# Cross attention: probabilities and values in fp32 with the value columns stationary in four 32-column strips, row sums by GpSimd

## The chip, the cores and the metric

The kernel runs on all 8 cores of one Trainium2 chip, one sample of the batch to a core, with no traffic between cores. The metric is the device time of the slowest core in microseconds (us), over several runs of the program.

## What is computed

A block of a Perceiver model: cross attention of 128 latents to 2048 context tokens, self attention over the latents, a mixture-of-experts attention and a feed-forward layer. The change touches the first alone:

```python
q = split_heads(layernorm(x) @ Wq + bq)      # 16 heads of 32
k = split_heads(context @ Wk + bk)           # 2048 keys
v = split_heads(context @ Wv + bv)
logits = where(mask, q @ k.T / sqrt(32), -inf)
x = x + merge_heads(softmax(logits) @ v) @ Wo + bo
```

All tensors are float32. For each sample x is 128 x 512 and the context 2048 x 512.

## The kernel before

The program is five blocks one after the other, each with one instruction stream per engine; at the end of a block all engines meet. `cross_attention` is the first block. Every engine there walks the same hand-written list of items, `cross_order()`, and issues its part of each item; semaphores tie the parts together. The order of the items is thus the order of work in each engine's queue.

Keys, queries, values and probabilities are each held as two bf16 parts, high and low, so that a product takes three (or, for the values, four half-empty) bf16 matmuls instead of one fp32 matmul. The context is turned into its two parts once (`context`), and then:

- `k_half`, `k`, `v_half`, `v`: TensorE projects 512 keys of a group of four heads, in two halves of 24 matmuls of 128 columns (values) or 6 of 512 columns (keys). ScalarE copies the high part out of PSUM, VectorE subtracts it for the low part (`k_split`, `v_split`). The key parts go to lanes by DMA (`ship`).
- `score`: one matmul of 512 columns, whose row maximum VectorE takes (L777); `peak` and `lanes` put the maximum into the query lanes.
- `turn`: four matmuls give the scaled, shifted logits of 512 keys transposed, keys on partitions and latents in columns. ScalarE takes the exponential twice, in fp32 to `probs` (L729) and in bf16 to `pT` (L731).
- `low`: VectorE subtracts the two for the low part (L791); four of these are GpSimd's (L585), and for the last heads VectorE also makes the high part (L790).
- `values`: TensorE holds 128 x 128 of `pT` stationary and moves the value columns of one head, 33 or 65 of them (32 low, 32 high, a column of ones for the row sum), 8 matmuls for 512 keys (L644). The result has latents on partitions.
- `gather`: VectorE takes the reciprocal of the row sum and scales and adds the parts (L811 to L813); `heads` transposes four heads (L232) and ScalarE copies them (L738); `out` multiplies by Wo in fp32 (L698).

The main loop runs over head h and step k = 0 to 3 (512 keys a step). For h below 10 a step holds one `score` for head h+2, one `turn` for head h, half a projection of a later group of heads and one `values` of two steps before. In h = 10 and 11 a step has two scores, so that all scores are done by h = 12; the projections end with step 1 of h = 11. In h = 12 to 15 turns, exponentials, low parts, values and three `out` are left.

Weights of the later blocks come as 1 MB pieces from `WeightStream`: SyncE loads them, ScalarE makes the high part (L182), VectorE or GpSimd the low part (L193), by the list `self.by`. The first four pieces are loaded during cross attention, once the projections are done with the context's memory, and there the item `ahead` lets GpSimd make both parts of the first two pieces (`stream.high(pool, ...)`, `stream.low(pool, ...)`). The other loads start with the block of `segment_attention`, which follows.

## Time and profile before

| what | us |
|---|---|
| three runs | 430.24, 432.58, 432.65 (median 432.58) |
| the profiled execution: first to last instruction on its slowest core (core 6) | 429.6 |
| spans of the 8 cores in that execution | 419.0 to 429.6 |
| cross attention's block on core 6 | 0 to 198.1 |
| self attention over latents (segment attention) | 198.1 to 235.6 |
| expert attention and feed-forward | 235.6 to 429.6 |

Busy over the span: TensorE 336.0 us (78%), VectorE 328.3 (76%), ScalarE 215.4 (50%), GpSimd 182.0 (42%). The mean granted TensorE clock of the cores is 0.884 to 0.898 of full speed (2.4 GHz). All numbers of this document are in us from the start of the span of core 6; a matmul's shown duration includes its way through the array, so the price of one in a row of them is the distance of their starts.

### The profile page before, as it was taken

The page shows a single profiled execution, that of the slowest core. Times are in us where ns is not written, and L with a number is a line of the kernel's source. Part 1 is how long each engine was busy: PE and PEld are TensorE (multiplying, and loading weights), DVE is VectorE, ACT ScalarE, POOL GpSimd, SP SyncE. Part 2 cuts the span into 40 slices and gives each one's busy share as a digit, 9 for nine tenths or more (in the row PEclk, how much of TensorE's full clock was granted, in tenths as well). Part 3 has the DMA queues.
Part 4 walks back from the last instruction along what each step waited for, and adds up shares of the span by engine and source line. Part 5 has one row for each costly group of instructions (what it writes and reads, how often), then busy time and mean ns, then how long its engine had stood idle before and what let it go on. Part 6 is the DMA issues. An engine that isn't in the chain of part 4 may idle for free. (4 is left out here: it accounts for less than half of the span.)

```text
span 429.6 us, 7526 instructions; the slowest of 8 cores (419.0 to 429.6 us)
## 1 busy us (share of the span) xinstructions
PE 336.0 (78%) x2999; PEld 222.2 (52%) x3024; DVE 328.3 (76%) x464; ACT 215.4 (50%) x285; POOL 182.0 (42%) x90
## 2 busy tenths in 40 slices
PE   4775999999999873277980990895979997995972
PEld 4334848957957752153840440662435554543962
DVE  0755488799899999974530499699999999757686
ACT  2734177677777563173550260476347776662450
POOL 5036000050000239604371064379166999775340
PEclk9798899999999975586996796699789999997998
DMA  7999013133203156002999999557549999400000
GB/s 154 289 272 205 13 30 91 34 122 95 50 10 96 48 169 223 0 2 58 335 328 345 308 179 345 235 195 265 201 134 334 337 343 346 194 0 0 2 2 24
DMA packets 16644, 68.89 MB, mean 160 GB/s; under 512 B 3916, under 2 KB 4300, under 8 KB 10210
## 3 DMA queue, kind: packets, MB, share of 16 engines
q1 hardware_dynamic: 15698, 67.94, 50.9%
q0 software_dynamic: 912, 0.48, 0.6%
q8 instruction: 24, 0.39, 0.4%
q14 instruction: 10, 0.08, 0.1%
HBM read 61.37 MB, written 0.26 MB: 143 GB/s over the span
## 5 line engine op out<-in xcount | busy, mean ns | idle before, releaser
L193 POOL TENSOR_TENSOR halves<-raw,halves 128x2048 bf16<-128x2048 f32 x20 | 93.1, 4666 | 67.1 <-ACT halves L182 67.1
L182 ACT CAST halves<-raw 128x2048 bf16<-128x2048 f32 x32 | 60.5, 1900 | 17.0 <-PE ma_psY L55 6.5
L729 ACT ACTIVATE xa_probs<-xa_psT 128x512 f32<-128x512 f32 x64 | 38.3, 598 | 42.9 <-PE xa_psT L628 42.0
L791 DVE TENSOR_TENSOR xa_pT<-xa_probs,xa_pT 128x512 bf16<-128x512 f32 x60 | 53.4, 893 | 0.4 <-ACT xa_pT L731 0.2
L193 POOL TENSOR_TENSOR halves<-context,halves 128x2048 bf16<-128x2048 f32 x9 | 44.8, 4982 | 7.5 <-ACT halves L182 7.2
L777 DVE TENSOR_REDUCE xa_row_max<-xa_psS 128x1 f32<-128x512 f32 x64 | 42.9, 685 | 5.4 <-PE xa_psS L616 4.6
L53 PE MATMUL xa_psP<-halves,context 128*128 128x128 bf16 x256 | 46.2, 224 | 0.0
L54 PE MATMUL xa_psP<-halves,context 128*128 128x128 bf16 x256 | 46.1, 224 | 0.0
L55 PE MATMUL xa_psP<-halves,context 128*128 128x128 bf16 x256 | 46.0, 223 | 0.0
L644 PE MATMUL xa_psO<-xa_v_parts,xa_pT 128*128 128x65 bf16 (+1 forms) x512 | 26.2, 192 | 18.3 <-DVE xa_pT L791 15.3
L644 PEld LDWEIGHTS xa_psO<-xa_v_parts,xa_pT 128*128 128x128 bf16 x512 | 22.7, 101 | 28.8 <-issue 14.3
L193 DVE TENSOR_TENSOR halves<-raw,halves 128x2048 bf16<-128x2048 f32 x12 | 35.3, 2938 | 1.1 <-ACT halves L182 1.1
L731 ACT ACTIVATE xa_pT<-xa_psT 128x512 bf16<-128x512 f32 x60 | 35.7, 595 | 0.0
L53 PE MATMUL ma_psV<-halves,ma_xT_parts 128*128 128x512 bf16 x60 | 24.8, 413 | 8.3 <-DVE ma_weighted L1199 5.4
L616 PE MATMUL xa_psS<-xa_k_lanes,xa_q_lanes 97*128 97x512 bf16 x64 | 24.3, 390 | 9.0 <-DMA xa_q_lanes<-xa_q_lo 4.9
L562 POOL DMA_DIRECT2D xa_q_lanes<-xa_q_hi x16 | 8.5, 537 | 51.8 <-DVE xa_q_lo L797 51.8
L585 POOL TENSOR_TENSOR xa_pT<-xa_probs,xa_pT 128x512 bf16<-128x512 f32 x4 | 5.3, 1333 | 57.1 <-ACT xa_pT L731 57.1
L182 ACT CAST halves<-context 128x2048 bf16<-128x2048 f32 x14 | 26.5, 1898 | 5.8 <-PEq L418 3.2
L53 PE MATMUL xa_psP<-context,halves 128*128 128x512 bf16 x56 | 22.0, 392 | 8.7 <-DVE context L771 8.7
L628 PE MATMUL xa_psT<-xa_q_lanes,xa_k_lanes 99*128 99x128 bf16 x256 | 26.8, 231 | 0.0
L54 PEld LDWEIGHTS xa_psP<-halves,context 128*128 128x128 bf16 x256 | 25.7, 100 | 1.1 <-issue 0.3
L54 PE MATMUL ma_psV<-halves,ma_xT_parts 128*128 128x512 bf16 x62 | 25.6, 413 | 0.4 <-issue 0.2
(249 smaller groups left out, 870.9 us busy)
## 6 DMA issues: line engine op xcount, KB each, us to landing
raw<-in_stream SPq DMA_DIRECT2D x32, 1024.0 KB, 10.2
context<-in_stream SPq DMA_DIRECT2D x16, 1024.0 KB, 9.3
xa_k_lanes<-xa_k_hi SPq DMA_DIRECT2D x64, 64.0 KB, 2.0
xa_k_lanes<-in_ctx SPq DMA_DIRECT2D x4, 512.0 KB, 9.9
xa_v_parts<-in_ctx SPq DMA_DIRECT2D x4, 512.0 KB, 11.8
xa_k_lanes<-xa_k_lo SPq DMA_DIRECT2D x32, 64.0 KB, 2.2
xa_wqo<-in_xattn_wq SPq DMA_DIRECT2D x1, 1024.0 KB, 18.3
xa_wqo<-in_xattn_wo SPq DMA_DIRECT2D x1, 1024.0 KB, 6.6
```

Of the source, the lines that this page charges most:

```text
L53: nc.tensor.matmul(out, left_hi[c], right_hi[c], start=(first and c == 0), stop=False)
L54: nc.tensor.matmul(out, left_hi[c], right_lo[c], start=False, stop=False)
L55: ins = nc.tensor.matmul(out, left_lo[c], right_hi[c], start=False, stop=(last and c == n - 1))
L182: (self.nc.scalar.copy(hi, raw) if by == "act" else self.nc.gpsimd.tensor_scalar(hi, raw, 1.0, None, ALU.mult)).then_inc(self.high_done, 1)
L193: engine.tensor_tensor(lo, self.raw[i % self.slots], hi, ALU.subtract).then_inc(self.low_done[by], 1)
L616: nc.tensor.matmul(out[:], q_lanes[0:MASK_LANE + 1, a, :], k_lanes[0:MASK_LANE + 1, a % (2 * HG), BLOCK * k:BLOCK * (k + 1)], start=True, ...
L628: ins = nc.tensor.matmul(out[:, i * P:(i + 1) * P], k_lanes[0:LANES, a % (2 * HG), kt * P:(kt + 1) * P], q_lanes[0:LANES, a, :], start=Tru ...
L644: ins = nc.tensor.matmul(to, left, right, start=(first and m == 0), stop=(last and m == 1))
L729: ins = nc.scalar.activation(probs[:, k, :], src, ACT.Exp, scale=DH ** -0.5)
L731: ins = nc.scalar.activation(block_of(0, k), src, ACT.Exp, scale=DH ** -0.5)
L777: nc.vector.tensor_reduce(row_max[:, a % 2, k:k + 1], src, AX.X, ALU.max).then_inc(s.sem_drained["S", "dve"], 1)
L791: nc.vector.tensor_tensor(block_of(1, k), probs[:, k, :], block_of(0, k), ALU.subtract).then_inc(s.sem_low["dve"], 1)
```

## The change

The exponential is taken once, in fp32, into one of two buffers of `probs`. The values are kept in fp32, in one part. `values` becomes four fp32 matmuls for 512 keys: strip i of the array (32 columns, PSUM partitions 32i to 32i+31) holds 32 value columns of one head and 128 keys, and the fp32 probabilities of these keys move, 128 columns; the strips sum four different quarters of the keys. For the row sums GpSimd adds up the four 512-key blocks of a head (three additions), and `sums` multiplies the result by ones in the same four strips; for the last two heads TensorE sums the four blocks itself (16 matmuls). `gather` is one copy of 256 columns out of PSUM, `combine` one fp32 matmul that adds the four strips and puts the head into its 32 rows, `heads` a reciprocal of 128 x 128 and a product on VectorE and, on ScalarE, the addition of the bias. The result has the layout that `out` wants, without a transpose. `v_split`, `low`, the second exponential and the low part of the values are gone. The first stream piece's parts are made by ScalarE and VectorE in head 15 (`ahead`, 0), the second piece's high part by ScalarE at the end (`ahead`, 1), and its low part by GpSimd in the next block.

```diff
-        self.by = ["dve" if (kind == "w2" and n % 2) or (kind != "w2" and i >= first and i % 2 == 0) or (kind, n) in (("out", 0), ("qk", 3)) else "pool"
+        self.by = ["dve" if (kind == "w2" and n % 2) or (kind != "w2" and i >= first and i % 2 == 0) or (kind, n) in (("qkv", 0), ("out", 0), ("qk", 3)) else "pool"
...
     def split(what, n, part):
-        yield what + "_split", n, part
-        if what == "k" and part % 2:
-            yield "ship", n, part // 2
+        if what == "k":
+            yield "k_split", n, part
+            if part % 2:
+                yield "ship", n, part // 2
+    def combine(h):
+        yield "combine", h, 0
+        if h % HG == HG - 1:
+            yield "heads", h // HG, 0
...
             yield "turn", h, k
-            if h or k:
-                yield "low", h - (k == 0), (k - 1) % KC
...
             if k == 2 and 0 <= (g := h - HG * (G - 1)) < G - 1:
                 yield "out", g, 0
+            if h == H - 1 and k == 3:
+                yield "ahead", 0, 0
             n, second = divmod(KC * h + k, 2)
             if n < len(fill):
                 what, *which = fill[n]
                 yield (what, *which) if second else (what + "_half", *which)
+            if k == 2 and h:
+                yield from combine(h - 1)
             if k >= 2:
                 yield "values", h, k - 2
             elif h:
                 yield "values", h - 1, k + 2
                 if k == 1:
+                    yield "sums", h - 1, 0
                     yield "gather", h - 1, 0
             if k == 1 and h == 3:
                 yield "queries", 1, 0
-            if k == 3 and h and h % HG == 0:
-                yield "heads", h // HG - 1, 0
-    yield "low", H - 1, KC - 1
     yield "values", H - 1, 2
     yield "values", H - 1, 3
+    yield "sums", H - 1, 0
     yield "gather", H - 1, 0
-    yield "ahead", 0, 0
-    yield "heads", G - 1, 0
+    yield from combine(H - 1)
+    yield "ahead", 1, 0
     yield "out", G - 1, 0
...
-                elif kind == "low":
-                    if low_by(a, k) == "pool":
-                        pool.wait_ge(*s.drained("turn", a, k))
-                        nc.gpsimd.tensor_tensor(block_of(1, k), probs[:, k, :], block_of(0, k), ALU.subtract).then_inc(s.sem_low["pool"], 1)
-                elif kind == "ahead":
-                    for i in range(2):
-                        stream.high(pool, i + 1, None, "pool")
-                        stream.low(pool, "pool", i + 1)
+                elif kind == "turn" and k and a < UNPOOLED:
+                    pool.wait_ge(*s.drained("turn", a, k))
+                    if k == 1 and a >= 2:
+                        pool.wait_ge(*s.full("values", a - 2, 0))
+                    acc = sums[:, a % 2, :]
+                    ins = nc.gpsimd.tensor_tensor(acc, probs[:, a % 2, 0, :] if k == 1 else acc, probs[:, a % 2, k, :], ALU.add)
+                    link.now(ins) if k < KC - 1 else ins.then_inc(summed, 1)
...
         def _(pe):
                     if a % HG == 0:
                         pe.wait_ge(*s.drained("v", a // HG, k))
-                    if a == HG * G // 2 and k == 0:
-                        pe.wait_ge(ones_ready, 1)
-                    pe.wait_ge(*s.low(a, k))
-                    for kt in range(4 * k, 4 * k + 4):
-                        first, last = kt == 0, kt == KT - 1
-                        both = (pT_parts[0][:, kt, :], v_parts[:, a // HG, kt, a % HG, :], psO[:, 0:2 * DH + 1])
-                        low = (pT_parts[1][:, kt, :], v_parts[:, a // HG, kt, a % HG, DH:], psO[:, DH:2 * DH + 1])
-                        for m, (left, right, to) in enumerate((low, both) if last else (both, low)):
-                            ins = nc.tensor.matmul(to, left, right, start=(first and m == 0), stop=(last and m == 1))
-                    if k == 3:
-                        ins.then_inc(s.sem_full["O"], 1)
+                    if k == 0 and a and a % HG == 0:
+                        pe.wait_ge(scaled, a // HG)
+                    pe.wait_ge(*s.drained("turn", a, k))
+                    for i in range(HG):
+                        nc.tensor.matmul(psO[i * DH:(i + 1) * DH, 0:P], v[:, a // HG, HG * k + i, a % HG * DH:(a % HG + 1) * DH],
+                                         probs[:, a % 2, k, i * P:(i + 1) * P], start=(k == 0), stop=(k == KC - 1))
+                elif kind == "sums":
+                    parts_of = [sums[:, a % 2, :]] if a < UNPOOLED else [probs[:, a % 2, b, :] for b in range(KC)]
+                    if a < UNPOOLED:
+                        pe.wait_ge(summed, a + 1)
+                    for n, y in enumerate(parts_of):
+                        for i in range(HG):
+                            ins = nc.tensor.matmul(psO[i * DH:(i + 1) * DH, P:2 * P], ones[:], y[:, i * P:(i + 1) * P], start=(n == 0), stop=(n == len(parts_of) - 1))
+                    ins.then_inc(s.sem_full["O"], 1)
+                elif kind == "combine":
+                    if a == 0:
+                        pe.wait_ge(stacked, HG)
+                    pe.wait_ge(*s.drained("values", a, 0))
+                    rows = slice(a % HG * DH, (a % HG + 1) * DH)
+                    nc.tensor.matmul(psO[rows, 2 * P:4 * P], collect[:], partial[:, a % 2, :], start=True, stop=True).then_inc(collected, 1)
...
-                elif kind == "heads":
-                    out = bank(*item)
-                    if a == G - 1:
-                        pe.wait_ge(*s.drained("score", H - 1, KC - 1))
-                        keep_clock(nc, psum["S"][s.bank("score", H - 1, KC - 1)], identity[:], 2)
-                    pe.wait_ge(*s.drained("values", HG * a + HG - 1, 0))
-                    turn(nc, out, o_tokens[:, a * P:(a + 1) * P], identity[:]).then_inc(s.sem_full["T"], 1)
                 elif kind == "out":
                     if a == G - 1:
-                        keep_clock(nc, psum["S"][s.bank("score", H - 1, KC - 1)], identity[:], 1)
-                    pe.wait_ge(*s.drained("heads", a, 0))
+                        pe.wait_ge(*s.drained("score", H - 1, KC - 1))
+                        keep_clock(nc, psum["S"][s.bank("score", H - 1, KC - 1)], identity[:], 3)
+                    pe.wait_ge(headed, a + 1)
                     ins = nc.tensor.matmul(psum["P"][s.bank("out", 0, 0)][:], oT[:, a, :], wqo[:, a, :], start=(a == 0), stop=(a == G - 1))
...
-                    if a:
-                        act.wait_ge(*s.low(a - 1, k))
-                    ins = nc.scalar.activation(probs[:, k, :], src, ACT.Exp, scale=DH ** -0.5)
-                    if not dve_high(a, k):
-                        ins = nc.scalar.activation(block_of(0, k), src, ACT.Exp, scale=DH ** -0.5)
-                    ins.then_inc(s.sem_drained["T", "act"], 1)
+                    if a >= 2 and k == 0:
+                        act.wait_ge(*s.full("values", a - 2, 0))
+                    nc.scalar.activation(probs[:, a % 2, k, :], src, ACT.Exp, scale=DH ** -0.5).then_inc(s.sem_drained["T", "act"], 1)
                 elif kind == "heads":
-                    act.wait_ge(*s.full(*item))
-                    nc.scalar.copy(oT[:, a, :], src[:, 0:P]).then_inc(s.sem_drained["T", "act"], 1)
+                    if a == 0:
+                        act.wait_ge(row_in, 32)
+                    act.wait_ge(scaled, a + 1)
+                    nc.scalar.activation(oT[:, a, :], scales[:, 1, :], ACT.Identity, bias=bv_col[:, a:a + 1]).then_inc(headed, 1)
...
                 elif kind == "v":
                     act.wait_ge(*s.full(*item))
-                    nc.scalar.copy(v_parts[:, a, 4 * k:4 * k + 4, :, HIGH], src.rearrange("p (k h d) -> p k h d", h=HG, d=DH)).then_inc(s.sem_high["P"], 1)
+                    nc.scalar.copy(v[:, a, 4 * k:4 * k + 4, :], src.rearrange("p (k n) -> p k n", n=P)).then_inc(s.sem_drained["P", "act"], 1)
+                elif kind == "ahead":
+                    stream.high(act, a + 1, None)
...
         def _(dve):
             link = Link(dve, link_sem)
+            dve.wait_ge(ident_done, 1)
+            for i in range(HG):
+                nc.vector.tensor_copy(collect[i * DH:(i + 1) * DH, :], identity[i * DH:(i + 1) * DH, i * DH:(i + 1) * DH]).then_inc(stacked, 1)
...
-                elif kind == "v_split":
-                    hi, out = (v_parts[:, a, 4 * k:4 * k + 4, :, p] for p in (HIGH, LOW))
-                    dve.wait_ge(*s.high(kind[0], a, k))
-                    nc.vector.tensor_tensor(out, bank_of(kind[0], a, k).rearrange("p (k h d) -> p k h d", h=HG, d=DH), hi, ALU.subtract).then_inc(s.sem_drained["P", "dve"], 1)
                 elif kind == "gather":
-                    cols = slice(a * DH, (a + 1) * DH)
                     dve.wait_ge(*s.full("values", a, 0))
-                    if a == 0:
-                        dve.wait_ge(row_in, 32)
-                    link.now(nc.vector.reciprocal(inv_sum[:, a:a + 1], psO[:, 2 * DH:2 * DH + 1]))
-                    link.now(nc.vector.scalar_tensor_tensor(o_part[:, a % 2, :], psO[:, LOW], inv_sum[:, a:a + 1], bv_row[:, cols], ALU.mult, ALU.add))
-                    nc.vector.scalar_tensor_tensor(o_tokens[:, cols], psO[:, HIGH], inv_sum[:, a:a + 1], o_part[:, a % 2, :], ALU.mult, ALU.add)\
-                        .then_inc(s.sem_drained["O", "dve"], 1)
+                    if a >= 2:
+                        dve.wait_ge(collected, a - 1)
+                    nc.vector.tensor_copy(partial[:, a % 2, :], psO[:, 0:2 * P]).then_inc(s.sem_drained["O", "dve"], 1)
+                elif kind == "heads":
+                    dve.wait_ge(collected, HG * (a + 1))
+                    if a:
+                        dve.wait_ge(headed, a)
+                    link.now(nc.vector.reciprocal(scales[:, 0, :], psO[:, 3 * P:4 * P]))
+                    nc.vector.tensor_tensor(scales[:, 1, :], psO[:, 2 * P:3 * P], scales[:, 0, :], ALU.mult).then_inc(scaled, 1)
+                elif kind == "ahead":
+                    stream.low(dve, "dve", a + 1)
                 elif kind == "out" and a == 0:
+                    dve.wait_ge(row_in, 32)
                     nc.vector.tensor_tensor(x, x, bo_row[:], ALU.add).then_inc(biased, 1)
```

Of the rest, the strips' sums, the two probability buffers and the small tiles are new buffers, the bias bv is loaded as a column, and the loads of the first projections' weights use the probability buffers.

## Rows read from the trace of the kernel before

**Rows 1.** Windows: length, busy us (instructions) per engine, TensorE clock, DMA share, GB/s.

```profile
61.00:140.00 79.00, 78.54 (x1092) 60.48 (x1098) 70.80 (x157) 56.31 (x108) 7.64 (x13) 1.00 0.28 72
140.00:160.00 20.00, 16.17 (x246) 13.41 (x245) 18.29 (x40) 12.23 (x26) 5.07 (x5) 0.91 0.37 100
160.00:180.00 20.00, 5.18 (x50) 3.08 (x50) 19.89 (x10) 4.36 (x9) 18.69 (x4) 0.50 0.40 135
180.00:198.10 18.10, 13.93 (x150) 9.00 (x147) 11.74 (x28) 9.23 (x18) 0.00 (x0) 0.71 0.00 1
```

**Rows 2.** Timeline of SyncE's queue after cross attention: start, us, engine, line.

```profile
199.42 7.12 SPq L171 DMA_DIRECT2D raw<-in_stream  x9
...
235.65 11.77 SPq L171 DMA_DIRECT2D raw<-in_stream  x4
```

**Rows 3.** Timeline of TensorE, 142 to 156: a half projection, values, score, turn.

```profile
142.28 0.22 PE L53 MATMUL xa_psP<-halves,context 128*128 128x128 bf16 x1
...
143.56 0.22 PE L55 MATMUL xa_psP<-halves,context 128*128 128x128 bf16 x1
143.62 0.38 PE L644 MATMUL xa_psO<-xa_v_parts,xa_pT 128*128 128x65 bf16 x8
143.84 0.38 PE L616 MATMUL xa_psS<-xa_k_lanes,xa_q_lanes 97*128 97x512 bf16 x1
144.06 0.39 PE L628 MATMUL xa_psT<-xa_q_lanes,xa_k_lanes 99*128 99x128 bf16 x4
```

**Rows 4.** Timeline of VectorE: the first instruction of `gather` for heads 11 and 15.

```profile
163.06 0.15 DVE L811 RECIPROCAL xa_inv_sum<-xa_psO 128x1 f32<-128x1 f32 x1
...
193.31 0.17 DVE L811 RECIPROCAL xa_inv_sum<-xa_psO 128x1 f32<-128x1 f32 x1 [0.62 <-PE xa_psO L644]
```

**Rows 5.** Timeline, 168 to 215: GpSimd and VectorE together, and VectorE alone.

```profile
164.40 4.51 POOL L193 TENSOR_TENSOR halves<-context,halves 128x2048 bf16<-128x2048 f32 x1
164.90 4.55 DVE L791 TENSOR_TENSOR xa_pT<-xa_probs,xa_pT 128x512 bf16<-128x512 f32 x1
...
180.74 0.68 DVE L791 TENSOR_TENSOR xa_pT<-xa_probs,xa_pT 128x512 bf16<-128x512 f32 x1
```

**Rows 6.** Timeline and one line's summary of TensorE: fp32 matmuls, some with few rows.

```profile
185.39 1.08 PE L698 MATMUL xa_psP<-xa_wqo,xa_oT 128*128 128x512 f32 x2
...
212.28 1.60 PE L912 MATMUL sa_scores<-sa_kT,sa_qT 32*128 32x64 f32 x16
...
217.62 1.89 PE L926 MATMUL sa_bank<-sa_v,sa_pT 128*128 128x64 f32 x16
...
277.07 0.38 PE L55 MATMUL ma_psV<-halves,ma_xT_parts 128*128 128x512 bf16 x1
277.38 3.50 PE L1124 MATMUL ma_quad<-ma_qkT 64*128 64x128 f32 x32
280.80 0.39 PE L53 MATMUL ma_psV<-halves,ma_xT_parts 128*128 128x512 bf16 x1
...
L1124 PE MATMUL ma_quad<-ma_qkT x32: 272/272/373, 277.4 to 280.6; 64*128 64x128 f32 x32
```

**Rows 7.** Groups by line, shapes apart: xcount | busy us, mean ns | idle before.

```profile
L791 DVE TENSOR_TENSOR xa_pT<-xa_probs,xa_pT 128x512 bf16<-128x512 f32 x60 | 53.4, 893 | 0.4 <-ACT xa_pT L731 0.2
L729 ACT ACTIVATE xa_probs<-xa_psT 128x512 f32<-128x512 f32 x64 | 38.3, 598 | 42.9 <-PE xa_psT L628 42.0
L585 POOL TENSOR_TENSOR xa_pT<-xa_probs,xa_pT 128x512 bf16<-128x512 f32 x4 | 5.3, 1333 | 57.1 <-ACT xa_pT L731 57.1
L811 DVE RECIPROCAL xa_inv_sum<-xa_psO 128x1 f32<-128x1 f32 x16 | 2.7, 167 | 5.6 <-PE xa_psO L644 5.4
L1212 DVE RECIPROCAL ma_sigmoid<-ma_left 128x256 f32<-128x256 f32 x1 | 1.8, 1752 | 0.0
```

**Rows 8.** Timeline, 168 to 215: the end of cross attention.

```profile
194.94 2.08 PE L698 MATMUL xa_psP<-xa_wqo,xa_oT 128*128 128x512 f32 x2
197.05 0.69 DVE L820 TENSOR_TENSOR x_tokens<-x_tokens,xa_psP 128x512 f32<-128x512 f32 x1 [3.00 <-PE xa_psP L698]
```

More of the change, by code:

```diff
@@ L242 @@
 HURRY = H - HG - 2
-def low_by(a, k):
-    return "pool" if HURRY <= a < HURRY + 2 and k % 2 == 0 else "dve"
+UNPOOLED = H - 2
 def cross_order():
@@ L395, in high @@
         return self.sem_high[self.pool(*item)], self.high_n[item]
-    def low(self, a, k):
-        by, n = self.low_n[a, k]
-        return self.sem_low[by], n
     def drained(self, *item):
```

57 lines of the change are left out of this document (18 added, 39 removed).

## The prediction, made before the changed kernel was run

> **What bounds the kernel now.** I read the windows of the profile first. From 61 to 140 (heads 0 to 9) TensorE is busy for 78.54 of 79.00 us at full clock, while VectorE has 8 us to spare; from 140 to 160 (heads 10 and 11) both are nearly full; from 160 to 180 TensorE works 5.18 of 20 us and falls to a granted clock of 0.50, the 1.2 GHz level, and VectorE and GpSimd are shown busy all the time, VectorE with 10 instructions only [rows 1].
>
> Then the timelines. One step of the first stretch is on TensorE: half a projection, 142.28 to 143.62, 1.34 us; `values` 0.22; `score` 0.22; `turn` 0.22 by the same kind of distance, together 2.0 us, and forty such steps are the 80 us up to 140 [rows 3]. So TensorE's own instructions are the bound there, and only they. In the stretch from 160 the timeline shows why nothing moves: a GpSimd subtraction of 128x2048 runs for 4.51 us from 164.40, and a VectorE subtraction issued at 164.90, which takes 0.68 alone, takes 4.55 and ends with it [rows 5]. These GpSimd instructions are the two stream pieces of `ahead`; four of them fill 18.69 of the 20 us [rows 1].
>
> After cross attention, the loads of the stream start at 199.42 and the next block at 235.65, as SyncE's queue gets through them at the DMA's pace [rows 2]. What is ahead of this (the low part of the second stream piece, now GpSimd's in that block) is hidden by it, and so is a delay of some 2 us that it causes VectorE there; if that cover were gone it would cost those 2 us. The end of cross attention therefore moves the whole end, us for us, and I sum up to 198.1.
>
> **Prices.** An fp32 matmul of 512 columns costs 0.86 us: two in 1.08 with a way through the array of about 0.22 [rows 6]. That is four times the 0.22 of bf16 [rows 3], so 128 moving fp32 columns cost 0.215 and are recorded as two pieces of 0.107. A new `values` block is four of these, against 0.22 now. One after the other they cost 0.86; all four strips at once 0.22. No row has strips side by side in columns. The nearest have few rows: L912 (32 rows, one change of strip in 16 records) takes 1.60 where L926, the same number of records on the full array, takes 1.89; L1124 (64 rows, one change in 32 records, the first to the last start 3.2 us) would take 31 x 0.107 = 3.3 without overlap [rows 6]. So a change of strip gives back about one record, 0.1 us, or a little more. That is what comes out if matmuls start in order: the second record of a matmul must wait for the first in its own strip, and the next strip's first record starts beside it. With a change at every matmul, each hides one of its two records: 4 x 0.107 = 0.43 a block. I take 0.43, as both rows fit it, and keep 0.22 and 0.86 for the range.
>
> Going in and out costs too. Before L1124 the last 512-column matmul starts at 277.07 and is through by 277.29, the first of the group starts at 277.38; its last record starts at 280.6, is through by 280.71, and the next matmul comes at 280.80: 0.09 each way, where full-array neighbours stand without a gap [rows 3, 6]. Each `values` block stands between full-array work, so I add 0.18 (bounds 0 and 0.3): 0.61 against 0.22, plus 0.39. The Trainium skill, page "TensorEngine Tiling (Array Packing)", section "Tiling Modes", says that a change of tiling mode drains the engine; this trace agrees, with its 0.09 each way.
>
> `sums` is four such matmuls behind the last block of its head, 0.43, and for heads 14 and 15 sixteen, 1.72. `combine` moves 256 fp32 columns, 0.43, in one strip; beside the values of other strips I let it hide 0.2.
>
> `heads` on VectorE: a reciprocal took 0.17 for 1 column and 1.75 for 256 [rows 7], so 128 columns take some 0.96; with `combine` 0.43, the product 0.25 and handovers `values` of heads 4, 8 and 12, which now wait for it, hold TensorE for some 1.5 us after their `combine`. Behind them in the queue is all of TensorE's work.
>
> **Part by part.** First stretch, forty steps: values 40 x 0.39 = +15.6, ten sums and ten combines 20 x 0.43 = +8.6, two stalls +3.0: +27.2. The work taken from VectorE (64 low parts at 0.69 when alone, 16 of the values, 53.4 us with the blocked ones for the first kind [rows 7]) and from ScalarE (60 second exponentials near 0.6) lies beside TensorE and gives nothing here.
>
> Second stretch, eight steps, 20 us now: TensorE would need 6 half projections (8.0), 16 scores (3.5), 8 turns (1.8), lanes 0.2, 8 values (4.9), 2 sums and combines (1.7): 20.1. VectorE, freed of its low parts, no longer holds it. Change 0.
>
> Third stretch, from 160 to the last `gather` at 193.31 [rows 4], 33.3 us: 16 turns 3.5, 18 values 11.0, sums 3 x 0.43 + 2 x 1.72 = 4.7, combines 1.7, three `out` 2.6, one stall 1.5: 25.0, as the two stream pieces are not GpSimd's any more. An exponential of 0.6 a step stays below the 1.5 of TensorE [rows 7]. Change -8.3. If GpSimd's additions (three a head at about 1.33 [rows 7], 4.0 in all, against 6 us a head here) were late, `sums` would wait; there is room for that.
>
> End: now 4.4 us from 193.31 to the end of the last addition [rows 4, 8]. After: copy 0.4, combine 0.43, reciprocal and product 1.2, ScalarE 0.3, `out` 0.86 at full clock, addition 0.69, handovers 0.6: 4.5. The first piece's parts, 1.9 on ScalarE and 2.3 on VectorE behind head 15's last exponential, can hold the last `gather` for 1 us. Change +1. ScalarE's high part of the second piece ends with the addition.
>
> What GpSimd's 42 additions do to VectorE: by [rows 5] they hold up an instruction that reads two operands in SBUF, for up to 1.3 us; VectorE has the room, two steps between `peak` and `lanes`. The start (0 to 61) loses four or so subtractions off the path: 0.
>
> Sum: 27.2 + 0 - 8.3 + 1 - 3 (16 combines x 0.2) = +17 us. The profiled execution's 429.6 is its span; the median of the runs is 3.0 above it, the lowest 0.6. I put the sum on the median: 432.6 + 17 = 449.6, rounded to **449 us**. With the bounds of the switch (0 to 0.3 over 66 blocks, -12 to +8) the case reaches from 438 to 458.
>
> **Rivals.**
> (a) All four strips run at once, the switch stays. A block costs 0.40, a sum 0.22: first stretch 7.2 + 6.5 + 3 = +16.7, second -2.1, third -8.3 - 3.8 - 0.6 - 1.7 = -14.4, end +1, combines -3: -2, or 431. L912's gain of 0.29 at one change, more than one record of 0.107, speaks for it; L1124's 0.1 against. The Trainium skill, "TensorE: Matmul & The Clock Gate", section "Part 3: Packing small matmuls — row/col tiling", has tiles start 4 ns apart and three column tiles run 2.38 times as fast; by that alone this is the case. The same section has matmuls start strictly in order, which for two records in one strip gives my 0.43; no run here shows either yet.
> (b) Faster: as (a), with no gap at the switch, as weights of 32 columns load in less time than those of 128. Minus 0.18 x 66 = -12 more: -14, or 419. The place is every `values`; it decides from the point where a block costs under about 0.35 us, as there the 8 us and more of the third stretch outweigh the rest. Speaking for it: the third stretch's gain, which is sure; against: both gaps in [rows 6].
> (c) The strips do not overlap at all: a block 1.04, a sum 0.86. First stretch 32.8 + 12.9 + 3 = +48.7, second +4.3, third +4.1, end +1: 491. Against it: L912 and L1124 both beat their serial price.
> (d) The row sums are GpSimd's bound: if an addition took 2.5 us, 7.5 a head, heads 12 and 13 would wait some 1.5 us each and the first stretch, 10 us a head, not at all: +3 on any case.
>
> **How the numbers follow.** Forecast 0.42, (a) 0.20, (b) 0.25, (c) 0.10, (d) or something else 0.03. This kernel's runs tell a change from none at about 1%, 4.3 us: 428.3 to 436.9. Faster: (b) and the low end of (a), 0.28. Slower: forecast, (c), (d) and little of (a), 0.54. Within: 0.18. The range takes in (b) from 418 on and the forecast's upper bound, rounded to 462; outside stay (c) and the lower half of (b), about 0.2. Both signs hold much, so: the likeliest case alone is 438 to 458.
>
> **What would show it.** Starts of consecutive `values` records: 0.05 apart on average says the forecast, 0.03 (a) or (b), 0.107 (c). The distance from the last full-array matmul to the first of a block, and out of it, shows the switch. A step in the first stretch should be 2.4 us and a head 10.3; the stretch of heads 12 to 15 about 25 without any 4 us VectorE instruction; TensorE idle for 1.5 us before `values` of heads 4, 8, 12; the blocks after cross attention as long as now. The prediction is wrong in its main step if a `values` block with its gaps takes under 0.4 us or over 0.9, and in its cover if the stretch from the stream loads to the next block is no longer 36 us.

## The result, and the profile after

The changed kernel takes **440.69 us** (median of 4 runs, 438.92 to 443.51); the kernel before took 432.62 beside it (430.24 to 432.73). The ratio is 1.0226, 95% interval 1.0179 to 1.0273: slower by 8.1 us, and the interval leaves open whether by more than 2%. The forecast was 449 within 418 to 462. Some executions of a program run in a slower state, in which the cores of a die get a lower TensorE clock and the time is some per cent longer; the medians and ranges here leave them out.

From the page of the changed kernel, its busy times and one of its groups by line (busy us, mean ns | idle before, who ended it); its slowest core is core 0, with a span of 437.1 us:

```profile
PE 361.6 (83%) x3228; PEld 221.8 (51%) x3228; DVE 285.5 (65%) x365; ACT 191.4 (44%) x227; POOL 212.0 (49%) x124
...
L565 POOL TENSOR_TENSOR xa_sums<-xa_sums,xa_probs 128x512 f32<-128x512 f32 x28 | 35.5, 1266 | 36.8 <-ACT xa_probs L706 36.7
```

L616 is now `values`, L565 an addition of row sums on GpSimd, L624 `sums`, L631 `combine`, L781, L786 and L787 copy, reciprocal and product of `gather` and `heads`. Windows of the same columns as [rows 1]. Heads 0 to 9, which lay at 61 to 140, now fill the first two, heads 10 and 11 (140 to 160 before) the third, and head 12 (160 to 180 before) the fourth:

```profile
57.00:136.00 79.00, 75.51 (x960) 48.68 (x959) 39.24 (x70) 30.24 (x56) 34.39 (x35) 0.98 0.21 55
136.00:158.00 22.00, 20.27 (x258) 12.71 (x255) 14.60 (x27) 8.46 (x16) 7.72 (x7) 1.00 0.28 67
158.00:174.00 16.00, 15.44 (x232) 10.84 (x229) 11.21 (x25) 7.32 (x15) 7.62 (x6) 1.00 0.28 82
174.00:182.00 8.00, 6.42 (x62) 3.04 (x60) 2.13 (x4) 3.04 (x6) 4.02 (x4) 0.73 0.96 279
```

In the first stretch TensorE is still the bound, but no longer without holes (75.51 of 79 us), and heads 0 to 9 take some 101 us instead of 79. VectorE has fallen to some half of its time, which TensorE does not feel there. In heads 10 and 11 TensorE works 15.44 of 16 us, where it worked 16.17 of 20 and VectorE 18.29. The stretch with TensorE at 5.18 of 20 us is gone: in its place TensorE works 6.42 of 8, at a lower mean clock (0.73).

**One step.** Timeline of TensorE, 102.5 to 112.1 (start, us): values, score, turn, half a projection; the second `values` here ends a head and has `sums` behind it, and at 109.07 a `combine` goes out together with a `values` block.

```profile
102.50 0.40 PE L592 MATMUL xa_psS<-xa_k_lanes,xa_q_lanes 97*128 97x512 bf16 x1
102.74 0.39 PE L604 MATMUL xa_psT<-xa_q_lanes,xa_k_lanes 99*128 99x128 bf16 x4
...
104.05 0.38 PE L55 MATMUL xa_psP<-context,halves 128*128 128x512 bf16 x1
104.36 0.43 PE L616 MATMUL xa_psO<-xa_probs,xa_v 128*32 128x128 f32 x8
104.71 0.39 PE L592 MATMUL xa_psS<-xa_k_lanes,xa_q_lanes 97*128 97x512 bf16 x1
...
106.61 0.43 PE L616 MATMUL xa_psO<-xa_probs,xa_v 128*32 128x128 f32 x8
106.85 0.40 PE L624 MATMUL xa_psO<-xa_sums,xa_ones 128*32 128x128 f32 x8
107.19 0.39 PE L592 MATMUL xa_psS<-xa_k_lanes,xa_q_lanes 97*128 97x512 bf16 x1
...
109.07 0.40 PE L631 MATMUL xa_psO<-xa_partial,xa_collect 128*32 128x256 f32 x1
...
109.84 0.39 PE L592 MATMUL xa_psS<-xa_k_lanes,xa_q_lanes 97*128 97x512 bf16 x1
...
112.09 0.39 PE L592 MATMUL xa_psS<-xa_k_lanes,xa_q_lanes 97*128 97x512 bf16 x1
```

The step with half a projection of the values, like the one in [rows 3], is 2.25 us (109.84 to 112.09) against 2.0; one with half a projection of the keys is 2.21 (102.50 to 104.71). From a `values` block to the next instruction it is 0.35 against 0.22; ahead of it the matmul before starts at 104.05 and is through after 0.215, at 104.27, and the block starts at 104.36: 0.09. `sums` adds 0.24 (106.61 to 106.85). `combine` and a block together take 0.77 (109.07 to 109.84), so `combine` adds 0.42. The fine windows of that first block (at 104.36) show how its records lie (columns: TensorE, its weight loads):

```profile
104.34:104.38 0.04, 0.03 (x4) 0.03 (x4) 1.00 0.01 0
...
104.42:104.46 0.04, 0.04 (x4) 0.04 (x8) 1.00 0.00 0
104.46:104.50 0.04, 0.04 (x6) 0.04 (x7) 1.00 0.00 0
104.50:104.54 0.04, 0.04 (x8) 0.01 (x2) 1.00 0.00 0
```

Four records are in the array in the first window and in those up to 104.46, two more by 104.50 and all eight by 104.54: the first four start together, and the other four some 0.1 us later. This is neither 0.05 between neighbours, which the forecast had, nor 0.107: all four strips run at once, and each takes its two records one after the other.

**The waits.** TensorE's waits from 57 to 205 on the slowest core (total us, times, longest):

```profile
PE xa_psO L616 <- DVE xa_scales L787: 5.0, 3, 1.7
PE xa_psO L631 <- DVE xa_partial L781: 3.4, 2, 3.1
PE xa_psO L624 <- POOL xa_sums L565: 2.2, 2, 1.8
```

The first row is the three stalls ahead of `values` of heads 4, 8 and 12, which were forecast with 1.5 each. The second of them in the timeline of all engines:

```profile
137.84 0.62 PE L631 MATMUL xa_psO<-xa_partial,xa_collect 128*32 128x256 f32 x2
...
138.50 0.96 DVE L786 RECIPROCAL xa_scales<-xa_psO 128x128 f32<-128x128 f32 x1 [0.68 <-PE xa_psO L631]
...
140.19 0.42 PE L616 MATMUL xa_psO<-xa_probs,xa_v 128*32 128x128 f32 x8 [1.73 <-DVE xa_scales L787]
```

The third row was not forecast. It is GpSimd's queue, in the timeline from 84:

```profile
84.86 1.08 POOL L544 DMA_DIRECT2D xa_q_lanes<-xa_q_hi  x2 [3.92 <-DVE xa_q_lo L772]
...
91.22 2.62 POOL L565 TENSOR_TENSOR xa_sums<-xa_sums,xa_probs 128x512 f32<-128x512 f32 x2
...
93.89 0.43 PE L624 MATMUL xa_psO<-xa_sums,xa_ones 128*32 128x128 f32 x8 [1.82 <-POOL xa_sums L565]
```

Twelve DMAs of the second `queries` take GpSimd 6.4 us to issue (84.86 to 91.22). Two additions of head 3 stand behind them in the queue, and TensorE waits 1.82 for them. On some cores a second loss follows. Windows in head 4 (the column before the DMA share is the granted clock) on the slowest core, and then the second of them on core 4, whose span is 431.1:

```profile
98.00:100.00 2.00, 1.61 (x15) 0.84 (x16) 0.83 (x3) 0.94 (x2) 0.00 (x0) 0.79 0.47 114
100.00:102.00 2.00, 2.00 (x9) 0.53 (x11) 1.41 (x3) 0.06 (x1) 1.26 (x1) 0.50 0.30 76
```

```profile
100.00:102.00 2.00, 2.00 (x20) 0.90 (x19) 1.97 (x4) 1.21 (x2) 1.27 (x1) 1.00 0.30 76
```

The wait of 1.82 and the stall of 1.68 lie 4.5 us apart (their ends at 93.89 and 98.39). On cores 0, 3, 6 and 7 TensorE's clock then fell to the 1.2 GHz level, and head 4 took 12.78 to 12.93 us between gathers; on the other four, with the same two waits, it took 11.27.

The end, all engines, where the second row of the waits has its 3.1:

```profile
194.81 1.06 PE L624 MATMUL xa_psO<-xa_probs,xa_ones 128*32 128x128 f32 x32
196.33 2.29 DVE L193 TENSOR_TENSOR halves<-context,halves 128x2048 bf16<-128x2048 f32 x1 [3.67 <-ACT halves L182]
198.54 0.42 DVE L781 COPY xa_partial<-xa_psO 128x256 f32<-128x256 f32 x1
...
201.88 2.08 PE L676 MATMUL xa_psP<-xa_wqo,xa_oT 128*128 128x512 f32 x2 [0.23 <-ACT xa_oT L714]
...
205.06 0.33 SPq L1393 DMA_DIRECT2D wsel<-in_wsel  x1
```

The last sums are through at 195.87 (194.81 + 1.06). The copy of the last `gather` comes at 198.54, as VectorE has the low part of the first stream piece ahead of it, and that waits for ScalarE's cast. By then TensorE is at 1.2 GHz and `out` takes 2.08, as it did before [rows 8]. The next part of the program starts at 205.06.

**Where the time went.** By the first `gather` instruction of each head (L781 now, [rows 4] before), core 0 after against core 6 before: up to head 0 61.66 against 66.89; heads 0 to 9 take 96.00 against 74.92; heads 9 to 11 15.70 against 21.25; head 12 7.16 against 17.03; heads 12 to 15 18.02 against 13.22; from there to the next part of the program 6.52 against 4.79; the rest 232.0 against 231.5. That is -5.2 + 21.1 - 5.6 - 9.9 + 4.8 + 1.7 + 0.5 = +7.4, of the two spans' 7.5. The 5.2 at the start are not put down to the change: the first `gather` comes at 63.0 to 67.5 on the eight cores of the kernel before (median 66.0), its median is 62.6 in this run, and in the experiments below with the changed kernel's start it is between 64.2 and 67.3. So this execution started early by chance, and its span hides some of what the change costs behind the first `gather`.

### The profile page after: what moved, and what is told of

Its sections match the earlier page's. It is cut to its first block and busy times, and to the rows that moved or that the text cites. A ratio compares the mean times of both kernels' runs of the same rounds, so it can differ in the third digit from the quotient of the medians.

```text
span 437.1 us, 7846 instructions; the slowest of 8 cores (429.3 to 437.1 us)
## 1 busy us (share of the span) xinstructions
PE 361.6 (83%) x3228; PEld 221.8 (51%) x3228; DVE 285.5 (65%) x365; ACT 191.4 (44%) x227; POOL 212.0 (49%) x124
## 5 line engine op out<-in xcount | busy, mean ns | idle before, releaser
L565 POOL TENSOR_TENSOR xa_sums<-xa_sums,xa_probs 128x512 f32<-128x512 f32 x28 | 35.5, 1266 | 36.8 <-ACT xa_probs L706 36.7
L53 PE MATMUL xa_psP<-halves,context 128*128 128x128 bf16 x256 | 44.3, 219 | 0.0
L193 POOL TENSOR_TENSOR halves<-context,halves 128x2048 bf16<-128x2048 f32 x8 | 40.3, 5042 | 8.2 <-ACT halves L182 8.2
L55 PE MATMUL xa_psP<-halves,context 128*128 128x128 bf16 x256 | 44.2, 219 | 0.0
L54 PE MATMUL xa_psP<-halves,context 128*128 128x128 bf16 x256 | 44.2, 219 | 0.0
L565 POOL TENSOR_TENSOR xa_sums<-xa_probs 128x512 f32<-128x512 f32 x14 | 17.8, 1270 | 47.4 <-ACT xa_probs L706 47.4
L616 PE MATMUL xa_psO<-xa_probs,xa_v 128*32 128x128 f32 x512 | 32.7, 292 | 5.1 <-DVE xa_scales L787 5.0
L53 PE MATMUL ma_psV<-halves,ma_xT_parts 128*128 128x512 bf16 x64 | 26.6, 415 | 8.3 <-DVE ma_weighted L1175 5.3
L53 PE MATMUL xa_psP<-context,halves 128*128 128x512 bf16 x64 | 25.7, 402 | 7.7 <-DVE context L752 7.7
L182 ACT CAST halves<-context 128x2048 bf16<-128x2048 f32 x16 | 30.3, 1897 | 4.0 <-PE ma_psY L55 2.5
L781 DVE COPY xa_partial<-xa_psO 128x256 f32<-128x256 f32 x16 | 6.8, 424 | 32.1 <-PE xa_psO L624 32.1
L55 PE MATMUL ma_psV<-halves,ma_xT_parts 128*128 128x512 bf16 x64 | 26.8, 418 | 0.0
L54 PE MATMUL ma_psV<-halves,ma_xT_parts 128*128 128x512 bf16 x64 | 26.6, 415 | 0.0
L53 PE MATMUL ma_psY<-halves,ma_gatedT 128*128 128x512 bf16 x64 | 24.3, 380 | 2.0 <-DVE ma_gatedT L1249 2.0
L55 PE MATMUL xa_psP<-context,halves 128*128 128x512 bf16 x64 | 25.7, 402 | 0.0
```

What stands on the lines that cost most here:

```text
L53: nc.tensor.matmul(out, left_hi[c], right_hi[c], start=(first and c == 0), stop=False)
L54: nc.tensor.matmul(out, left_hi[c], right_lo[c], start=False, stop=False)
L55: ins = nc.tensor.matmul(out, left_lo[c], right_hi[c], start=False, stop=(last and c == n - 1))
L182: (self.nc.scalar.copy(hi, raw) if by == "act" else self.nc.gpsimd.tensor_scalar(hi, raw, 1.0, None, ALU.mult)).then_inc(self.high_done, 1)
L193: engine.tensor_tensor(lo, self.raw[i % self.slots], hi, ALU.subtract).then_inc(self.low_done[by], 1)
L565: ins = nc.gpsimd.tensor_tensor(acc, probs[:, a % 2, 0, :] if k == 1 else acc, probs[:, a % 2, k, :], ALU.add)
```

## The experiments

Theory A, formed on the trace: strips run beside one another, each with its own two records in order, so a block costs 0.107 us times the records of its fullest strip, and a visit to the strips some 0.2 beside that; the change loses that, three stalls, the GpSimd queue and the held last `gather`, and gains what GpSimd's stream pieces cost. Rival B: what TensorE pays for a block is the change of tile and a fixed time, not the records of the fullest strip. Of the gain, the rival is that it comes from VectorE's lighter work and not from the two pieces.

**1. One strip for all matmuls of a block.** All four matmuls of a `values` block go to strip k, the number of the step. Each strip then holds the sum of one step, and `combine` adds the four strips to the same result.

```
- psO[i * DH:(i + 1) * DH, 0:P] ... start=(k == 0), stop=(k == KC - 1)
+ psO[k * DH:(k + 1) * DH, 0:P] ... start=(i == 0), stop=(i == HG - 1)
```

> The changed kernel with all four matmuls of a values block in one strip (the strip is the step's number, so four strips are still used in turn, one per block). Theory A, strips run at the same time however their records are ordered: a block grows from 0.25 to 0.86 us, its 8 records start 0.107 apart, 64 blocks cost some 35 us more: about 475 us. Theory B, the rule of the prediction (only neighbouring records of different strips overlap): the same here, 0.86 a block. Theory C, the small moving size and not the strips makes the block short: no change, 441 us.

472.22 us, ratio 1.0976 (1.0852 to 1.1100). Timeline of TensorE, core 4:

```profile
112.83 1.03 PE L616 MATMUL xa_psO<-xa_probs,xa_v 128*32 128x128 f32 x8 [1.58 <-DVE xa_scales L787]
113.79 0.39 PE L592 MATMUL xa_psS<-xa_k_lanes,xa_q_lanes 97*128 97x512 bf16 x1
```

The block is 0.96 to the next instruction, eight records of 0.107 and 0.10. With the same sizes in one strip the block is 0.61 longer, so what makes it short is the strips' running beside one another.

**2. Two strips at a time.** As before, with the block's four matmuls on two strips.

```
+ j = 2 * (k % 2) + i % 2
+ psO[j * DH:(j + 1) * DH, 0:P] ... start=(k < 2 and i < 2), stop=(k >= 2 and i >= 2)
```

> The changed kernel with the four matmuls of a values block in two strips, alternating (the two strips change with the step). Theory A (all strips at once): two rounds of 0.215, a block 0.43 us, plus 0.2 a block and 12 us in all: about 453 us. Theory B (in order, each change of strip hides one record): two alternating strips do as well as four, no change, 441 us.

451.70 us, ratio 1.0499 (1.0397 to 1.0601).

```profile
112.05 0.63 PE L617 MATMUL xa_psO<-xa_probs,xa_v 128*32 128x128 f32 x8
112.61 0.39 PE L592 MATMUL xa_psS<-xa_k_lanes,xa_q_lanes 97*128 97x512 bf16 x1
```

0.56. The three kernels give 0.96, 0.56 and 0.35: 8, 4 and 2 records in the fullest strip. The steps between them, 0.40 and 0.21, are 4 and 2 times about 0.1, and what is left is 0.10 to 0.14 for the way out. A holds, and B, which has no place for the number of records, falls; the forecast's rule, one of two records hidden at each change of strip, would have given 0.43 and the way out, for four strips as for two.

**3. The kernel before, with its stream pieces off GpSimd alone.** No strips. ScalarE does the high parts and VectorE one low part after the last head.

```
+ if h == H - 1 and k == 3:
+     yield "ahead", 0, 0
...
- yield "ahead", 0, 0
+ yield "ahead", 1, 0
...
-     for i in range(2):
-         stream.high(pool, i + 1, None, "pool")
-         stream.low(pool, "pool", i + 1)
...
+ elif kind == "ahead":                  # ScalarE
+     stream.high(act, a + 1, None)
...
+ elif kind == "ahead" and a == 1:       # VectorE
+     stream.low(dve, "dve", 2)
```

> The kernel before with one part of the change alone: the first stream piece is made by ScalarE (behind the last exponential) and VectorE (behind the last gather), the second piece's high part by ScalarE, nothing of it by GpSimd in cross attention. If the 17 us between the gathers of heads 11 and 12 are GpSimd's hold on VectorE's operands, that distance falls to about 5 us and the time to about 421 us; no VectorE subtraction takes over 1.5 us there. Rival: these heads are late for another reason, or the pieces cost at the end what they save: 430 to 433 us.

**415.66 us** (414.81 to 417.69), ratio 0.9655 (0.9582 to 0.9727): it beats both kernels and is 5 below the 421 expected. The window that was 5.18 of TensorE and 18.69 of GpSimd in [rows 1], then heads 10 and 11 (from the `gather` of head 9 to that of head 11) here, core 2, and in the changed kernel, core 0:

```profile
160.00:180.00 20.00, 15.73 (x226) 11.17 (x227) 17.43 (x40) 16.62 (x31) 0.00 (x0) 0.84 0.55 182
...
145.39:163.20 17.81, 13.98 (x211) 11.37 (x210) 16.49 (x35) 10.58 (x22) 3.83 (x3) 0.90 0.35 102
...
157.66:173.36 15.70, 15.14 (x231) 10.74 (x230) 10.90 (x24) 6.98 (x14) 7.07 (x6) 1.00 0.25 77
```

In the first of them VectorE does 40 instructions instead of 10, none of them over 0.8 us. From the `gather` of head 9 to that of head 15 it is 34.6 us (145.39 to 180.02, core 2) instead of 51.5. So the larger part of what the change gains is in moving two stream pieces off GpSimd. The lighter VectorE has a part too: in heads 10 and 11, each with two scores a step, this kernel takes 17.81 us, of which TensorE waits 3.4 for VectorE's row maxima, and the changed kernel 15.70, with 0.6 of waits, although TensorE has more to do. Against this kernel, the strips with all that comes with them cost 25 us (440.69 - 415.66).

**4. The low part of the first piece one place later on VectorE.** In the changed kernel, VectorE's subtraction comes behind the last `heads` instead of ahead of the last `gather`.

```
- elif kind == "ahead":
-     stream.low(dve, "dve", a + 1)
+ elif kind == "ahead" and a == 1:
+     stream.low(dve, "dve", 2)
```

> The changed kernel with VectorE's low part of the first stream piece moved behind the last gather and the last product. Theory: the last gather waited 2.6 us for it (it starts at 198.54 while TensorE's last sum is through by 195.9), so the kernel ends 2.6 us earlier, about 438 us. Rival: the low part then delays the last addition or the next block's start by as much: 441 us.

437.96 us (434.34 to 440.60), ratio 1.0172 (1.0057 to 1.0288): as expected, but too wide to tell 438 from the change's 440.69. The trace tells more, all engines on core 6:

```profile
201.56 1.06 PE L624 MATMUL xa_psO<-xa_probs,xa_ones 128*32 128x128 f32 x32
202.68 0.42 DVE L781 COPY xa_partial<-xa_psO 128x256 f32<-128x256 f32 x1 [3.27 <-PE xa_psO L624]
...
205.59 1.12 PE L676 MATMUL xa_psP<-xa_wqo,xa_oT 128*128 128x512 f32 x2 [0.94 <-ACT xa_oT L714]
...
208.27 0.33 SPq L1393 DMA_DIRECT2D wsel<-in_wsel  x1
```

The copy follows the sums at once, TensorE keeps its clock (`out` 1.12 instead of 2.08), and from the last sums to the next part it is 6.7 us instead of 10.25 (194.81 to 205.06). On all eight cores the last head takes 3.70 us between gathers instead of 6.31. The end is shorter by 3.5 us here. The times of this run alone do not show that the whole is.

**5. Two `values` blocks together.** Steps 0 and 1 at step 3, steps 2 and 3 at the next head's step 1, with `sums` and `gather`: half as many visits to the strips, and `heads` has a step to be done in.

```
+ if k == 3:
+     yield "values", h, 0
+     yield "values", h, 1
...
+ if k == 1:                    # the head after
+     yield "values", h - 1, 2
+     yield "values", h - 1, 3
+     yield "sums", h - 1, 0
+     yield "gather", h - 1, 0
```

> The changed kernel with the values blocks of two steps issued together (steps 0 and 1 of a head with step 3, steps 2 and 3 with step 1 of the next head). Half as many entries into and exits from the strips, and the first block of heads 4, 8 and 12 now comes one step after combine. Theory: a block costs 0.36 us of which 0.24 is the strips and 0.12 the way in and out, so 32 x 0.12 = 3.8 us less, and the three stalls of 1.6 us before heads 4, 8 and 12 shrink to about 0.3 with the drop of the clock behind the third: together -8 us, about 432. Rival: in and out cost nothing and the 0.12 is the matmuls' own: only the stalls, -4 us, 436.

433.24 us (431.20 to 435.95), ratio 1.0062 (1.0020 to 1.0105), 7 us below the change. Timeline of TensorE, core 4:

```profile
100.46 0.62 PE L643 MATMUL xa_psO<-xa_partial,xa_collect 128*32 128x256 f32 x2
101.01 0.39 PE L604 MATMUL xa_psS<-xa_k_lanes,xa_q_lanes 97*128 97x512 bf16 x1
...
102.85 0.64 PE L628 MATMUL xa_psO<-xa_probs,xa_v 128*32 128x128 f32 x16
103.43 0.39 PE L604 MATMUL xa_psS<-xa_k_lanes,xa_q_lanes 97*128 97x512 bf16 x1
```

Two blocks take 0.58 where two apart take 0.70: the second costs 0.23, and the way out, 0.12, is paid once. A head is 9.42 us instead of 9.66, and heads 4 and 8 take 9.25 each on this core instead of 11.27. The larger part of the gain is the stalls, not the switches.

The stall ahead of head 4's `values` is gone, and the wait for GpSimd's sums is 2.07. On cores 0, 2 and 7 the clock fell behind this wait alone, and head 4 took 10.5 to 10.7 us instead of 9.25. Core 0, timeline and window:

```profile
95.84 0.65 PE L636 MATMUL xa_psO<-xa_sums,xa_ones 128*32 128x128 f32 x8 [2.07 <-POOL xa_sums L577]
...
96.00:98.00 2.00, 2.00 (x15) 0.90 (x12) 1.35 (x3) 0.50 (x1) 1.02 (x1) 0.50 0.00 0
```

**6. The second `queries` DMAs on SyncE's queue.**

```
+ sp.wait_ge(q_lo, 2)
+ for i in range(HG):
+     for lanes, p in enumerate((0, 0, 1)):
+         sp.dma_start(q_lanes[...8 + i:16:HG, :], q_parts[p][...]).then_inc(q_more[i], 16)
...
- elif kind == "queries":                 # GpSimd
+ elif kind == "queries" and a == 0:
```

> The changed kernel with the twelve DMAs that bring the second half of the query lanes issued by SyncE instead of GpSimd. Theory: they stood in GpSimd's queue ahead of head 3's last additions and made the sums of head 3 late (gather of head 2 to gather of head 3 13.4 us, against 9.8 in the kernel before, where a head costs 1.6 less): now 11.4 to 11.6, -1.9 us, 439. Rival: the extra is TensorE's own work of that head: no change in that distance.

436.39 us (two runs, 434.36 and 438.42), ratio 1.0144 (1.0024 to 1.0265). Head 3 takes 11.36 us between gathers instead of 13.39, and head 4 11.26 to 11.36 on all eight cores, none at the lower clock (four of eight in the changed kernel). The wait for GpSimd's sums is down to 0.4 on core 0. Behind the stall of head 12, however, the clock now fell on six cores of eight (heads 12 and 13 together 12.4 to 12.5 us), where it fell on one in the changed kernel (13.93 against 11.52 on the others).

**7. The row sums by VectorE.** The same additions, one step later, on VectorE instead of GpSimd.

```
+ yield "add", h - (k == 0), (k - 1) % KC
...
- ins = nc.gpsimd.tensor_tensor(acc, ..., ALU.add)
+ ins = nc.vector.tensor_tensor(acc, ..., ALU.add)
```

> The changed kernel with the row-sum additions made by VectorE one step after each exponential (0.69 us each) instead of GpSimd (1.27 each). Theory: GpSimd's additions are hidden but for head 3 (its queue) and heads 12 and 13 (about 0.4 us each): -2.5 us in those places, no change in the distance of the other gathers (9.66 us), 438. Rival: they hold up VectorE (0.16 us instructions take 1.15 beside them) and so the whole step: distances of 9.66 fall.

441.61 us (two runs), ratio 1.0266 (1.0159 to 1.0372): 3.6 above the number expected. Head 3 takes 11.36 here too, and a head 9.66 as with GpSimd, so up to head 10 GpSimd's additions cost TensorE nothing beside the queue. Head 11 takes 6.0 to 6.3 us instead of 5.1. Head 12 takes 6.07 on the three cores (1, 2 and 7) that kept the full clock, against 6.65 with GpSimd, and 7.3 to 8.2 on the other five, whose granted clock has a stretch of 5 us at 0.66 to 0.72 between 175 and 185. Heads 11 to 13 together are 16.4 on the three cores, against 16.6. From the first `gather` to the last it is 130.5 us on these cores, against 130.6 for GpSimd's additions without the queue (experiment 6, its shortest). So the two engines do equally well here at the same clock; the excess over 438 is that clock and an early part that ended later (the median of the first `gather` is 66.6, against 62.6).

**8. Experiments 4, 5 and 6 together.**

> The changed kernel with the three edits together: values in pairs of steps, the query DMAs on SyncE, the low part of the first stream piece behind the last gather. If the prices add, -8 - 2 - 3 = -13 us: about 427 us, still 11 above the 415.7 of the kernel before without GpSimd's pieces, as fp32 strips cost TensorE some 1.3 us more a head. Rival: the three overlap (all of them give TensorE idle time back that the next wait takes): 433 or more.

426.64 us (423.24 to 428.74), ratio 0.9904 (0.9865 to 0.9943), 14 us below the change and 11 above experiment 3. Windows from the first `gather` to the last, core 2 of this kernel and then core 2 of experiment 3:

```profile
67.80:188.50 120.70, 117.60 (x1667) 79.63 (x1666) 64.60 (x123) 52.47 (x96) 48.17 (x38) 1.00 0.29 81
...
70.50:180.00 109.50, 101.66 (x1473) 79.01 (x1472) 98.07 (x217) 78.68 (x151) 11.64 (x16) 0.97 0.32 90
```

The rest is no wait: TensorE is busy for 16 us more, and idle for 3 us instead of 8.

**The kernels from the first `gather` to the last** (all but experiment 1's). The part ahead of it ends anywhere from 60 to 71 us, from core to core and from run to run, in all these kernels. Without it the kernels are told apart more finely than by their times. One execution of each, eight cores, us:

| kernel | median | shortest |
|---|---|---|
| before | 124.2 | 123.3 |
| changed | 133.4 | 132.6 |
| 2, two strips | 140.95 | 140.9 |
| 3, before without GpSimd's pieces | 109.6 | 109.4 |
| 4, low part later | 131.7 | 130.0 |
| 5, pairs | 126.3 | 125.5 |
| 6, DMAs on SyncE | 131.6 | 130.6 |
| 7, sums by VectorE | 132.6 | 130.5 |
| 8, experiments 4 to 6 together | 120.7 | 120.6 |

Against the changed kernel the shortest are 2.6 less for the subtraction's place, 7.1 for the pairs and 2.0 for the queue, 11.7 in sum, and 12.0 less for all three together.

## Why the prediction came out as it did

**The values block: the direction was right, the price too high.** The forecast was 0.61 with both ways; measured are 0.35 and the 0.09 ahead of it, 0.44. That is above the 0.4 below which the prediction called its main step wrong, so the starts and experiments 1 and 2 decide. The step that failed is the rule from the two nearest rows, that each change of strip hides one of two records. Rows with one change among 16 or 32 records could not tell it from full overlap, and I let L1124's 0.1 weigh more than L912's 0.29. Experiments 1 and 2 put rival (a)'s mechanism in its place: the fullest strip's records count. The block went up by 0.22, where (a) had 0.18 and the forecast 0.39. `sums` was put at 0.43 and took 0.24, and the sixteen matmuls of it for heads 14 and 15, put at 1.72, took some 0.86 (the 32 records at 194.81 are shown with 1.06, the way through the array included), eight records in each strip. The Trainium skill, "TensorE: Matmul & The Clock Gate", "Part 3: Packing small matmuls — row/col tiling", lets column tiles run side by side; experiment 1's 0.96 against 0.35 agrees. The same section of the Trainium skill has all matmuls start and end in the program's order. The forecast took this to hold for the two records of each matmul as well, and the fine windows do not bear that out: four records begin within 0.04 us, and as two records in one strip are 0.107 apart (experiment 1), they are the first records of four matmuls, with all the second ones behind them.

**The switch held.** It was forecast at 0.09 each way; it measured 0.09 in and 0.10 to 0.14 out, and rival (b) with it fell. The Trainium skill, "TensorEngine Tiling (Array Packing)", "Tiling Modes", has a change of tiling mode drain the engine; the trace agrees with those gaps.

**Combines hid nothing.** I took 3 us off for sixteen of them. In experiment 5 one alone takes 0.55 to the next instruction, its 0.43 and 0.12. In the changed kernel it goes out with a `values` block and adds 0.42, its full price: by theory A its strip then holds 0.43 and the two records of one of the block's matmuls, 0.64 in all, and with the way out that is the 0.77 measured. A head is 1.6 us longer than before (9.66 against 8.08), of which four blocks are 0.9, `sums` 0.24 and the combine 0.42.

**Stalls.** Three at 1.5 were forecast, and 1.7, 1.7 and 1.6 measured; the reciprocal took 0.96 as interpolated. The cover held as well: from the stream loads to the next block it is 36.6 us (206.38 to 242.99) against 36.2 [rows 2], and the end moved us for us. SyncE's queue, core 0:

```profile
206.38 7.63 SPq L171 DMA_DIRECT2D raw<-in_stream  x9
...
242.99 16.69 SPq L171 DMA_DIRECT2D raw<-in_stream  x5
```

**The first stretch**: +27.2 for ten heads were forecast, by the same prices 24.8 for the nine from the `gather` of head 0 to that of head 9, and +21.1 measured. (The sum counted forty blocks, ten sums and ten combines up to 140, where the list of items has 38, nine and nine: 1.6 too much.) Nine times the 1.6 is 14.4, two stalls are 3.3, and two terms were not in the sum. One is GpSimd's queue, 2.0: I wrote that there is room for the additions, counted GpSimd's busy time and not what stands ahead of them in its queue. The other is the lower clock on four cores, 1.6 us more for head 4. It came behind two waits close together; experiment 6, with the wait for the sums gone, has it on none in that head, and experiment 5, with the stall gone, on three. So it does not take both.

**The late heads**: the third stretch was forecast at 25.0 from 160, and head 12 to the last gather took 25.2 (173.36 to 198.54). That is agreement of a sum and not of its parts. Blocks are cheaper by 0.17 each, some 3 us over eighteen, and the sums by 2.3; the hold of the last `gather`, put at 1 in the end's sum, is 2.6 (6.31 against 3.70 in experiment 4); and after the stall of head 12 the clock fell on the slowest core (0.73 from 174 to 182), which cost 2.4 against the others (heads 12 and 13 13.93 instead of 11.52). Cheaper matmuls and dearer waits, 5.3 against 4.0, nearly cancel; that the stretch came out as forecast is luck.

In the second stretch the forecast had 0 and the change gained 5.6 from the `gather` of head 9 to that of head 11 (21.25 to 15.70). GpSimd's first piece starts at 158.93, ahead of the border at 160 and of head 11's `gather` at 163.06; without the pieces the kernel before takes 17.81 (experiment 3), so 3.4 of the 5.6 are theirs, which the forecast had in its third stretch. The other 2.1 are VectorE's lighter work, as rival (a) had them: the forecast's 20.1 for TensorE held too dear blocks and sums.

**The end**: +1 forecast, +1.7 measured from the last `gather`. The lower clock of `out` was there before, so it is no loss, but experiment 4 shows that 3.5 us of the end can be had by one subtraction's place.

So the median lies between (a)'s 431 and the forecast's 449. TensorE's own work follows (a) but for the combines, and waits that neither case had fill in. Behind the first `gather` the two slowest cores differ by 12.6 us, where (a) has -2, so 14.6 are to be found: the queue 2.0, the lower clock 1.6 and 2.4, the held `gather` 1.6 more than put down, combines unhidden 3, and blocks at +0.22 instead of +0.18, 2.6 over 64. These sum to 13; the rest is not resolved from the traces. That the range holds the result is in part luck: waits that the forecast did not have stand where it granted too little overlap.

**What stays open**: why the clock fell at head 4 on four cores and not on the four others with the same waits, and why in experiment 6 it fell later on six. The same waits went ahead of a fall on some cores and not on others. The split of the 14 us of experiment 8 by times is 7.4 (pairs), 4.3 (queue) and 2.7 (the subtraction's place), of which the last two have wide intervals; the stretches between the gathers give 7.1, 2.0 and 2.6 where the clock stayed up, and the end another 1 for the last.

## What to carry to other kernels

A change that carries two edits is read best as two: here moving two stream pieces off GpSimd was worth -15 us (415.66 against 430.89 beside it) and the strips in fp32, with all that comes with them, +25, and the kernel with the first alone wins. Where an engine gets new work with room to spare, read its queue at the moment the work comes due, its DMA issues too, and not its busy share. When one engine is the bound for 80 us, work taken from another one there gives nothing, and 0.2 us put on each of its steps is paid forty times. Before a time is explained by one core's late heads, the clock of that stretch is to be read on all eight: in experiment 7 it made head 12 look 2 us dearer on five of them.

## What the hardware showed that I had not expected

- Four 32-column strips in fp32 run fully at once: a block of eight records (two per matmul) takes 0.23 us beside its ways in and out, two strips 0.44, one 0.86.
- A GpSimd subtraction of 128x2048 holds a VectorE subtraction for its whole 4.5 us [rows 5]; the way from the `gather` of head 9 to that of head 15 took 17 us less without GpSimd's four instructions on the two pieces (two high parts, two subtractions), and the kernel 15.
- Short waits of TensorE can cost more than themselves, and not every time. Behind two of 1.8 and 1.7 us, 4.5 us apart, four cores of eight fell to the 1.2 GHz level and a head took 12.8 to 12.9 us instead of 11.3; behind a single one of 2.1 us (experiment 5) three fell, and behind one of 1.6 us none at head 4 and six at head 12, where one of 0.6 lies 4 us ahead of it (experiment 6). The other cores had the same waits and kept 2.4 GHz.
- A `combine` of 256 columns in one strip adds its full 0.42 us when it goes out with a block that runs in all four strips: the fullest strip sets the time.
